# An audio tower's layer on one core: layer norm halves regrouped, exponential split by PSUM bank, a semaphore of its own for the tokenizer bias, other fill products

**Trace summary.** One profiled execution on the slowest core, in us unless ns is written; L12 is line 12 of the kernel. 1 busy time (PEld: TensorE's weight loads), 2 busy tenths in 40 slices (PEclk: granted clock), 3 DMA queues, 4 the chain that ended last, 5 costly groups with the idle time before them and its releaser, 6 DMA issues. The chain is left out here.

```text
span 1310.0 us, 34922 instructions
## 1 busy us (share of the span) xinstructions
PE 1132.9 (86%) x13233; PEld 845.0 (65%) x13233; DVE 1112.0 (85%) x1854; ACT 979.9 (75%) x1677; POOL 337.1 (26%) x742
## 2 busy tenths in 40 slices
PE   5956589989999899989999899989998999988885
PEld 4635367766676667766677677766676667666664
DVE  1112199999999999999999999999999999999993
ACT  2126288887889788878888888878888888766674
POOL 1022512242124312251214312431225122311001
PEclk9979699999999999999999999999999999989998
DMA  2100100010001100011001000110001100100000
GB/s 74 47 0 1 55 10 20 20 56 19 14 18 56 32 20 20 20 47 31 20 20 56 28 15 20 49 39 20 18 17 52 32 20 20 56 27 20 18 18 25
DMA packets 36764, 37.52 MB, mean 29 GB/s; under 512 B 5048, under 2 KB 36472, under 8 KB 36600
## 3 DMA queue, kind: packets, MB, share of 16 engines
q1 hardware_dynamic: 36600, 35.31, 8.8%
HBM read 22.80 MB, written 12.49 MB: 27 GB/s over the span
## 5 line engine op out<-in xcount | busy, mean ns | idle before, releaser
L609 PE MATMUL pair<-stack 98*128 98x128 bf16 (+1 forms) x3072 | 472.4, 247 | 69.1 <-ACT wT L920 46.1
L609 PEld LDWEIGHTS pair<-stack 98*128 98x128 bf16 (+1 forms) x3072 | 276.6, 98 | 256.4 <-issue 130.3
L929 ACT ACTIVATE pen<-pair,top_b 128x746 bf16<-128x746 f32 x384 | 339.6, 884 | 96.6 <-DVE top_b L1070 91.7
L1057 DVE MAX8 top_a<-pair 128x8 f32<-128x746 f32 x384 | 357.7, 932 | 34.3 <-PE pair L609 33.7
L920 ACT ACTIVATE wT<-pair 128x768 f32<-128x768 f32 x384 | 311.5, 811 | 78.5 <-PE pair L609 78.3
L1070 DVE MAX8 top_b<-rest 128x8 f32<-128x746 f32 x384 | 356.5, 928 | 10.2 <-issue 0.7
L1063 DVE MATCH_REPLACE8 rest<-top_a,pair 128x746 f32<-128x746 f32 x384 | 355.0, 925 | 0.3 <-issue 0.3
L609 PE MATMUL pair<-neg_big,pen 128*128 128x128 bf16 x2304 | 310.6, 220 | 0.0
L609 PEld LDWEIGHTS pair<-neg_big,pen 128*128 128x128 bf16 x2304 | 226.3, 98 | 5.3 <-issue 0.2
L582 POOL CAST shift<-top_a 128x2 bf16<-128x2 f32 x192 | 37.2, 194 | 682.1 <-DVE top_a L1057 523.6
L609 PE MATMUL pair<-wT,v_aug 128*32 128x128 f32 x4608 | 148.7, 278 | 0.9 <-ACT wT L920 0.9
(11 more groups left out here) (116 smaller groups left out, 1217.2 us busy)
## 6 DMA issues: line engine op xcount, KB each, us to landing
qk_parts<-parts SPq DMA_DIRECT2D x48, 192.0 KB, 2.0
stack<-qk_parts SPq DMA_DIRECT2D x128, 72.0 KB
stack<-qk_parts SPq DMA_DIRECT2D x128, 48.0 KB
stack<-qk_parts SPq DMA_DIRECT2D x128, 24.0 KB
x_sb<-in_x_dram SPq DMA_DIRECT2D x8, 375.0 KB
out_dram<-res SPq DMA_DIRECT2D x8, 320.0 KB
out_dram<-res SPq DMA_DIRECT2D x8, 53.0 KB
W_rows<-in_L_tok_W_dram SPq DMA_DIRECT2D x1, 320.0 KB, 3.3
```

The costliest lines, as they stand in the source:

```text
L609: return nc.tensor.matmul(o, lhsT=l, rhs=r, start=start, stop=stop, skip_group_check=True)
L929: nc.scalar.activation(halves(pen[:, s, 0:N]), pair[s][:, :, 0:H2], ACT.Relu, bias=top_b[:, s, 7:8], scale=-1.0).then_inc(s_pen, 1)
L1057: apart(nc.vector.max(top_a[:, s, :], pair[s][:, :, 0:H2])).then_inc(s_ta, 1)
```

**Starting point.**

- median of 3 runs: 1311.89 us (1311.22 to 1312.39)
- the profiled execution: 1311.79 us
- its span, first to last instruction: 1310.0 us
- busy: PE, weight loads, DVE: 1132.9, 845.0, 1112.0 us
- busy: ACT, POOL: 979.9, 337.1 us
- granted clock of PE, mean: 0.975
- first scan of DVE (top_a): 160.12 us

**Task.**

```python
h = relu(concat(x[:, i:i+746] for i in 0..4) @ W.T + b)      # tokenizer, 5 taps
h = gamma * (h - mean) * rsqrt(var + eps) + beta             # mean, var over batches and tokens
h = h + attn(layernorm(h))      # one head of 128: softmax(q k^T / sqrt(128)) x
y = layernorm(h); y = y + conv3(y) + pos_b                   # depthwise, 3 taps
q, k, v = split(y @ qkv_w.T + qkv_b)                         # 8 heads of 16
logits = q k^T / sqrt(128)     # keep each query's 16 largest keys, softmax over them, weights @ v
out = h + heads @ wo_w.T + wo_b
```

**Patch.** The bias load has its own semaphore, for which ACT waits ahead of the first relu. PE's first pair goes batch by batch (transposes, convolution, transposes, convolution), and the later pairs as before. DVE's operations of layer norm 1 are dealt to the four slots in another order, and POOL scales the first half at place 2. The exponential is two instructions, one for each bank, and masked waits for the first ahead of key block 0 and for the second ahead of block 3; the counts of s_wT double. The tables of fills are set anew.

```diff
-WARM_MID = {4: 1, 12: 2, 16: 2, 20: 2, 24: 2, 28: 2, 42: 2}
-WARM_ROWS = {0: 3, 4: 5, 8: 1, 32: 3, 36: 3, 40: 4, 44: 3}
-WARM_END = {4: 1, 8: 1, 12: 1, 16: 1, 20: 1, 24: 1, 42: 1}
+WARM_MID = {4: 2, 8: 1, 12: 2, 16: 2, 20: 2, 24: 2, 28: 2, 42: 2}
+WARM_ROWS = {0: 5, 4: 6, 8: 1, 32: 5, 36: 3, 40: 5, 44: 5}
+WARM_END = {4: 1, 8: 1, 12: 1, 16: 1, 20: 1, 24: 1, 26: 1, 42: 2}
...
-ALONE_END = {4: 3, 8: 3, 12: 3, 16: 3, 20: 3, 24: 3, 28: 3, 32: 1, 36: 1, 40: 3}
+ALONE_END = {2: 2, 4: 3, 8: 3, 10: 2, 12: 3, 14: 2, 16: 3, 18: 2, 20: 3, 22: 2, 24: 3, 28: 3, 32: 2, 34: 2, 36: 2, 38: 2, 40: 3}
...
-            sp.dma_start(vec[:, 0:1], tok_b.rearrange("(p a) -> p a", a=1)).then_inc(s_w_tok, 16)
+            sp.dma_start(vec[:, 0:1], tok_b.rearrange("(p a) -> p a", a=1)).then_inc(s_w_bias, 16)
...
-                for ln, at, tiles in ((0, AGGR1_AT, range(3)), (0, AGGR1_AT, range(3, NT)),
+                for ln, at, tiles in ((0, STATS1_AT, range(3)), (0, AGGR1_AT, range(3, NT)),
...
-            pe.wait_ge(s_w_tok, 32)
+            pe.wait_ge(s_w_tok, 16)
...
+            for u in range(2):
+                columns(0, u, True)
+                convolution(0, u, True)
+            with pe.Fori(1, B // 2) as p:
                 for u in range(2):
+                    columns(p, u, False)
                 for u in range(2):
+                    convolution(p, u, False)
...
-                if n:
-                    pe.wait_ge(s_wT, n)
                 for k in range(NT):
+                    if n and k % 3 == 0:
+                        pe.wait_ge(s_wT, 2 * n - 1 + k // 3)
...
+                if first:
+                    act.wait_ge(s_w_bias, 16)
...
-                nc.scalar.activation(wT[:, (i // GROUP) % 2, :, i % GROUP, :].rearrange("p (f k) q -> p f k q", f=2),
-                                     pair[2][:, :, 0:3 * P].rearrange("p f (k q) -> p f k q", q=P),
-                                     ACT.Exp).then_inc(s_wT, 1)
+                for f in range(2):
+                    nc.scalar.activation(wT[:, (i // GROUP) % 2, 3 * f:3 * f + 3, i % GROUP, :],
+                                         pair[2][:, f, 0:3 * P].rearrange("p (k q) -> p k q", q=P),
+                                         ACT.Exp).then_inc(s_wT, 1)
...
                 if p == STATS1_AT:
                     statistics(0, range(0, 3), fb)
                 if p == AGGR1_AT:
-                    aggregates(0, range(0, 3), fb)
+                    statistics(0, range(3, NT), fb)
...
                 if p == STATS1_AT:
-                    statistics(0, range(3, NT), fb)
+                    aggregates(0, range(0, 3), fb)
                 if p == AGGR1_AT:
                     aggregates(0, range(3, NT), fb)
```

More of the change, by code:

```diff
@@ L246, in audio_tower_kernel @@
         s_w_tok = sem("tokenizer_weights_loaded")
+        s_w_bias = sem("tokenizer_bias_loaded")
         s_w = sem("other_weights_loaded")
@@ L299, in audio_tower_kernel @@
         s_st = sem("masked_scoresT")
-        s_wT = sem("weightsT_ready")
+        s_wT = sem("half_weightsT_ready")
         s_pv = sem("head_output")
@@ L617, in _, with columns, convolution @@
             pe.wait_ge(s_wc, 2)
-            def tok(p, first):
-                for u in range(2):
[L622 to L628, removed]
-                for u in range(2):
[L630 to L641, removed]
+            def columns(p, u, first):
+                pe.wait_ge(s_xin[u], 16 * (p + 1))
+                if not first:
+                    pe.wait_ge(s_xT, 2 * p + u - 1)
+                for t in range(NT):
+                    last = nc.tensor.transpose(pair[u][:, t // 3, XR * (t % 3):XR * (t % 3 + 1)],
+                                               x_sb[0:XR, u, t, :], ident[0:XR, 0:XR])
+                last.then_inc(s_xps, 1)
+            def convolution(p, u, first):
+                pe.wait_ge(s_xT, 2 * p + u + 1)
+                if not first:
+                    pe.wait_ge(s_h, 2 * p + u - 1)
+                for f in range(2):
+                    for c in range(TAPS):
+                        last = mm(pair[2 + u][:, f, 0:H2], W_cols[:, c, :], xT[:, u, H2 * f + c:H2 * f + c + H2],
+                                  c == 0, c == TAPS - 1)
+                last.then_inc(s_conv, 1)
+            for u in range(2):
+                columns(0, u, True)
+                convolution(0, u, True)
+            with pe.Fori(1, B // 2) as p:
+                for u in range(2):
+                    columns(p, u, False)
+                for u in range(2):
+                    convolution(p, u, False)
             pe.wait_ge(s_xT, B)
@@ L763, in rows @@
                 if n:
-                    pe.wait_ge(s_wT, n)
+                    pe.wait_ge(s_wT, 2 * n)
                 pe.wait_ge(s_shift, n // 2 + 1)
@@ L770, in products @@
             def products(g, number):
-                pe.wait_ge(s_wT, GROUP * number + GROUP)
+                pe.wait_ge(s_wT, 2 * (GROUP * number + GROUP))
                 if number:
```

**Forecast.** DVE's own work was taken to bound the main stretch, with 20.2 us of recoverable waits, after a serial head. Terms -4.6 - 0.6 - 14.4 + 3.5 - 5.0 = -21.1 took 1311.8 to 1290.7 us; range 1281 to 1302.

**Effect.** Run time went down by 1.5%.

| | before | after |
|---|---|---|
| median, beside one another on one chip | 1311.56 us (1309.73 to 1312.39, 4 runs) | 1290.79 us (1290.31 to 1291.89, 4 runs) |
| ratio, 95% interval | | 0.9845 (0.9828 to 0.9862) |
| the profiled execution; its span | 1311.79; 1310.0 us | 1290.31; 1288.6 us |
| start to the first scan | 160.12 us | 155.81 us |
| first scan to the end of the last | 1129.03 us | 1112.08 us |

The account below looks back on a forecast made before the run.

Parts of the forecast that it names:

- start: bias semaphore, first pair: Tokenizer: PE's first transposes no longer wait for the bias, so the next pair starts sooner; -4.6 us (-2.5 to -5.5).
- layer norm in the head: Prologue: layer norm 1's first-half aggregates come three statistics earlier; -0.6 us (0 to -1).
- six boundaries: Place 6, fronts 2 to 7: DVE's waits of 0.85 and 1.40 us go; -2.40 each, -14.4 us.
- fills: Twelve more products a batch beside a front, uncovered only at place 8; +3.5 us for seven batches (-2 to +18.5).
- split: main stretch and tail: Earlier masks bring scores sooner: 4.7 us of DVE's waits back, 0.3 at the tail; -5.0 us.
- the new order, whose step I priced: First pair: second tile's transposes and copy now stand between the two convolutions, adding 1.6 us; next pair at 25.3.
- The predicted 3.2 us into the period for a half: POOL ends the first half 3.2 us into place 4 and the second likewise into place 6.
- The rival of blocked scalings: POOL's three scalings each wait for a DVE scan, ending 2.8 us later; the -14.4 is lost: 1305 us, chance 0.04.
- a sign that was missed: Place 8, with two more fills, was to last over 6.1 us.
- the ceiling that I had set from listed waits: DVE's main-stretch waits outside the boundaries: 20.2 - 13.5 = 6.7 us, of which 4.7 was taken back.
- ACT busy up by 30 to 65: Sign for the split exponential: ACT's busy time rises 30 to 65 us; the sum had +0.07 a tile, 27 us.
- become the bound: Rival: two exponentials cost ACT 0.17 us more a tile, making ACT the bound; 1324 us, chance 0.04.

Follow-up runs that it names:

- experiment 3: Kernel before with only the layer norm 1 edits (DVE's slots, POOL's place): 1297.89 us, ratio 0.9898.
- experiment 7: Changed kernel with the old tables of fills: 1288.33 us, ratio 0.9826 against the kernel before.
- experiment 5: Kernel before with only the exponential split by bank: 1305.08 us, ratio 0.9949.
- experiment 1: Kernel before with only the bias semaphore, first pair in its old order: 1308.01 us, ratio 0.9967.
- experiment 2: Kernel before with only the bias semaphore and the first pair batch by batch: 1308.1 us, ratio 0.9976.
- experiment 4: Changed kernel with POOL scaling the first half at its old place, DVE's new order kept: 1304.36 us, ratio 0.9943 against the kernel before.
- experiment 6: Changed kernel with PE waiting for both exponentials before masking the next tile: 1299.41 us, ratio 0.9902 against the kernel before.

**Why the prediction was right, term by term.**

| term | predicted, us | measured, us | where |
|---|---|---|---|
| start: bias semaphore, first pair | -4.6 | -3.5 | first hb, mean of 9 profiles with it (74.5; 73.8 to 75.3) against 3 without (78.0; 77.1 to 78.5) |
| layer norm in the head | -0.6 | -0.7 | first hb to the first transposes of xn: 8.31 before, 7.62 after (7.50 to 7.82 in the eight profiles with the new order) |
| six boundaries | -14.4 | -13.4 | main stretch, experiment 3 |
| fills | +3.5 | +2.8 | main stretch, changed kernel against 7; 2.2 of it at place 8 |
| split: main stretch and tail | -5.0 | -6.5, -0.2 | main stretch, experiment 5; profiles before and after |

*Start.* The mechanism was right, and two of its steps were met closely: first transposes predicted at 4.1, found at 3.72; the first tile at 7.5, found at 7.56. The second pair came at 26.69 instead of 25.3. I had given the lower clock on the first convolution 0.5 us; it costs 8.86 - 6.54 = 2.3 us there, against 0.7 before, 1.6 more. The clock's rise comes at 12.9 to 16.0 us in the nine profiles with the semaphore, so part of this is chance. And the new order, whose step I priced, showed no gain (experiments 1 and 2).

*Layer norm in the head.* The rows answer to the earlier trace rows; POOL takes the variance after three statistics and three aggregates:

```profile
77.19 0.68 DVE L1022 BATCH_NORM_STATS2 ln_stats<-h 128x6 f32<-128x128 f32 x3 [2.50 <-ACT h L872]
78.34 0.24 POOL L514 TENSOR_SCALAR ln_ve<-ln_mv 128x3 f32<-128x3 f32 x1 [4.24 <-DVE ln_mv L1027]
79.94 2.35 POOL L524 TENSOR_SCALAR xn<-h,ln_mv,ln_rstd 128x128 f32<-128x128 f32 x3
```

*Boundary.* The predicted 3.2 us into the period for a half was 3.37, and both waits went, as experiment 4 shows by bringing them back. Six boundaries give 13.9 by place 6 alone in the whole change, with the split helping: place 6 at 5.64 there and 5.77 without it. That is the one place where one part visibly helps another; on the whole they add up: -2.9, -13.1 and -5.9 us (experiments 2, 3 and 5) make -21.9, and all three together (experiment 7, beside the same runs of before) gave -22.6.

The rival of blocked scalings is out: three take 2.36 us at 702.15, beside a full DVE, and 2.35 in the head. The Trainium skill (GPSIMD Engine Reference, section 8, Key points) has GpSimd contend with VectorE instructions in a two-port mode or with two SBUF inputs; the trace shows no such price beside these scans, and the time is that without it (1290.8, not 1305). The prediction priced the rival by that rule, but its condition on inputs isn't met here: of the three scans, top_a and rest read the scores' banks in PSUM and top_b reads rest alone, so none scans two SBUF inputs. Whether one of them runs in a two-port mode, no run shows.

*Fills.* Two more products at place 8 cost 0.36 us a batch, less than the 0.45 to 0.6 that I took, and in six batches, not seven: 2.2 us. So place 8 lasts 6.02 us and not over 6.1, a sign that was missed. The other 0.6 of the 2.8 is the balance of two periods on which the lower clock falls differently in the two kernels (experiment 7), so no run shows it to be the fills'. The wait at the fills of step 40 in the last batch but one was there before (1.28 us; 1.41 now), so the change neither added nor took it.

*Split.* The gain exceeds what I took, and, with 6.7, is at the ceiling that I had set from listed waits; the ceiling was wrong in kind, since nearly half of the gain never was a listed wait (experiments 5 and 6). The 0.3 that I took at the tail can't be seen against its spread of 2.4 us. The price on ACT was over-estimated: 14.2 us busy over 384 tiles is 0.037 a tile, not 0.07, so "ACT busy up by 30 to 65" was missed (the sum itself had 27). ACT still waits 116 us for DVE ahead of the penalty, so it didn't become the bound. The Trainium skill (Perfetto Trace Analysis, Optimizing Scalar/DVE Operations) advises breaking up instructions of an engine that isn't saturated where it causes bubbles on another; this case agrees, with PE's wait down by 49.6 us for 14.2 us of ACT, but experiment 6 adds the condition that the waiter uses the first piece.

The measured terms sum to -21.5, as the two profiles differ. Against the forecast they are off by +1.1, -0.1, +1.0, -0.7 and -1.7, which cancel to -0.4: that the sum came so close is partly luck, and what held is the mechanism of each part. Two things stay open: why the lower clock falls on other stretches from one execution to another, in the head and at place 10 of the last batch, and whether the new order of the first pair is worth anything, as the rise of the clock varies by more than such a gain.

**What to carry to other kernels.**

- Where a helper engine does a long job between two short, urgent ones, ask where the job ends within the period, and move one half to the period before. Here the place of that half in GpSimd's order was worth 13 us; VectorE's new order, which feeds it, was worth nothing without it.
- A view of waits understates what lateness costs on a pipelined engine. Compare busy time at an equal number of instructions, or lengths of periods, before setting a ceiling on what an earlier release can give.
- A fill product is free only where nothing that the bounding engine waits for is queued behind it, and its own wait (here for a copy-out) belongs to its price. Put fills where the clock falls, which a run without any shows; and as where it falls varies between executions, don't judge them by a single profile.

**What the runs showed of the hardware.**

- TensorE started every execution at the lower of its two levels: the first convolution products came 0.62 us apart up to the first record of the clock, at 12.9 to 19.1 us, and 0.31 apart from there on. A start that is moved ahead can put more products into that stretch (eight instead of four here), and gave 3.5 instead of 4.6 us.
- Splitting one exponential of 768 columns (0.811 us) into two of 384 (0.496 us each) cost ACT only 0.037 us of busy time: the two overlap by 0.14 us (2 x 0.496 - 0.811 - 0.037).
- Scans of VectorE in a row overlap by about 0.08 us, so lateness of that size shows as busy time and not as a wait: some 2.5 of the split's 6.5 us were of this kind.
- Without fills the mean clock of the last batch fell from 0.97 to 0.77, and all of them together were worth 17.6 us.
